# Loading order, row normalisation, query rows and two small VectorE operations of an attention and feed-forward kernel

### What is the reference?

```
xn = layernorm(x)                          # x: 4 x 1024 x 256
q  = rope(rmsnorm(xn @ Wq + bq))           # 16 heads of 128
lk, lv = rope(rmsnorm(xn @ Wlk + blk)), xn @ Wlv + blv
w  = softmax over 4 rows of (xn @ Wcmp + bcmp)
entries = weighted sums of 4 rows          # 256 entries
ck, cv = rope(rmsnorm(entries @ Wk + bk)), entries @ Wv + bv
sparse = softmax over the 8 largest of q.ck (masked) @ cv
         # p = e / max(sum(e), 1e-9)
local  = softmax of q.lk in a window of 128 @ lv
s = ((sparse + local) * 0.5) @ Wo + bo
g = silu(fwht(silu(xn @ W1.T) * (xn @ W3.T)) @ W2.T)
out = x + s * g
```

### What was edited?

The first rows are loaded with only the small constants and the logit weights beside them; all other loads are issued once these rows have landed. W1 and W3 come in two quarters and a half, and the small parameters and tables in pieces. VectorE normalises three row tiles, ScalarE five. The queries' rows, formed before by TensorE with two diagonal matrices, are formed by a scaled copy on ScalarE and multiply-adds on VectorE. The shift writes six strided elements instead of two; the guard is a maximum over pairs beside a constant, and the factor 2 moves into the values. Warm-up products are split up.

```diff
-("keep", P), ("next", P)
+("keep", 1), ("next", 1)
...
+            sp.dma_start(sml[:, 0:logit], small[:, 0:logit]).then_inc(wcmp_in, 16)
+            sp.wait_ge(x_in[0], 16)
             load_weights(0, 1)
             load_rows(1)
...
+            load_up(0)
             sp.dma_start(c_spread, spread).then_inc(spread_in, 16)
             load_weights(0, 0)
+            load_up(1)
...
+            load_up(2)
             load_weights(0, 2)
...
+            def normalise_rows(n):          # ScalarE, tiles (6, 7), then (0, 1, 2)
+                act.wait_ge(ln_shift, n + 1)
+                for t in BY_ACT[n]:
+                    act.activation(xrow[:, t, :], xrow[:, t, :], ACT.Identity, bias=lnn[:, t:t + 1],
+                                   scale=lnr[:, t:t + 1]).then_inc(xa_rows, 1)
+            def queries_kept(k):
+                act.wait_ge(xtl_done, k + 1)
+                act.activation(xqf[:, k, :], SC[k][:, :], ACT.Copy, scale=cst("keep")).then_inc(xqk_done, 1)
...
-                dve.tensor_scalar(nm[:, i, :], st[:, i, 0:9:8], 0.1 * NEG, nrq[:, q % QB, h:h + 1], ALU.max,
+                two_threes = st[:, i, :].rearrange("p (a b) -> p a b", a=2)[:, :, 0:3]
+                three_twos = nm[:, i, :].rearrange("p (a b) -> p a b", a=3)[:, :, 0:2]
+                dve.tensor_scalar(three_twos, two_threes, 0.1 * NEG, nrq[:, q % QB, h:h + 1], ALU.max,
                                   ALU.mult).then_inc(max_done, 1)
...
-                dve.tensor_scalar(den[:, i, :], den[:, i, :], DEN_MIN, 2.0, ALU.max, ALU.mult).then_inc(den_done, 1)
+                dve.tensor_reduce(larger[:, i, :], den[:, i, :, :], AX.X, ALU.max).then_inc(den_done, 1)
...
+            def queries_next(k):            # VectorE: xqf = xqf + next * following rows
...
             row_statistics(0)
-            normalise_rows(0)
-            row_statistics(1)
+            row_shifts(0)
+            normalise_rows()
+            row_logits(0, 5)
             for n in range(KC + 1):
                 rows_low(n)
-            normalise_rows(1)
-            row_logits(0, 4)
-            queries_low(0)
+            row_statistics(1)
+            for k in range(KC):
+                queries_next(k)
+            row_shifts(1)
             add_bias(0)
-            queries_low(1)
-            row_logits(4, 5)
+            row_logits(5, NT)
             add_bias(1)
-            row_logits(5, NT)
...
             keep_warm(WARM, J[2])           # WARM: 22 before, 20 after
+            pe.wait_ge(x_in[0], 16)
+            keep_warm(4, J[2])
+            pe.wait_ge(ln_stats, len(GROUPS[0]))
+            keep_warm(3, J[2])
+            pe.wait_ge(ln_rstd, 1)
+            keep_warm(3, J[2])
             pe.wait_ge(consts_in, 16)
             key_rows()                      # now row tile by row tile
-            query_rows()
             keep_warm(6, J[2])
```

More of the change, by code:

```diff
@@ L68, in layout @@
     return out, at
-SM, SM_COLS = layout((("kw", D), ("qw", D), ("kws", ROT), ("qws", ROT), ("wcmp", HID), ("bcmp", 1), ("bk", D),
+SM, SM_COLS = layout((("wcmp", HID), ("bcmp", 1), ("kw", D), ("kws", ROT), ("qw", D), ("qws", ROT), ("bk", D),
                       ("wkv", KC * 2 * D), ("bv", D), ("bo", HID), ("bvt", NH), ("qwt", 1), ("kwt", 1)))
-CS, CS_COLS = layout((("ident", P), ("keep", P), ("next", P), ("group", CT), ("had", P), ("natural", C // P * C)))
+CS, CS_COLS = layout((("ident", P), ("keep", 1), ("next", 1), ("group", CT), ("had", P), ("natural", C // P * C)))
 BF, BF_COLS = layout((("ident", P), ("mask_l", 2 * 2 * P), ("mask_s", MS[QT])))
@@ L120 @@
 WO_STEPS = (7, 20, 38, 52)
-WARM = 22
+WARM = 20
 def timetable():
@@ L227, in program @@
         lns, lnm, lnr = sb("lns", [P, NT, 6], F32), sb("lnm", [P, NT, 2], F32), sb("lnr", [P, NT], F32)
+        lnn = sb("lnn", [P, NT], F32)
         early, _ = layout((("x", NT * HID), ("dot", 2 * HID), ("bd", NT * CT), ("ent", KC * C), ("lw", RATIO * NT),
@@ L255, in program @@
         marked = sb("marked", [P, 2, C], F32)
-        st = sb("st", [P, 2, 10], F32)
-        nm = sb("nm", [P, 2, 2], F32)
-        den, rden = sb("den", [P, 2, 2], F32), sb("rden", [P, 4, 2], F32)
+        st = sb("st", [P, 2, 16], F32)
+        nm = sb("nm", [P, 2, 9], F32)
+        den, rden = sb("den", [P, 2, 2, 2], F32), sb("rden", [P, 4, 2], F32)
+        larger = sb("larger", [P, 2, 2], F32)
         prob = sb("prob", [P, 4, W], F32)
@@ L275, in cst @@
             return cs[rows, a:b]
-        ident, keep, following = cst("ident"), cst("keep"), cst("next")
+        ident = cst("ident")
         natural = cst("natural").rearrange("p (e c) -> p e c", e=ET)
@@ L302, in program @@
         w2_in, wo_in, xr_in, o_out = sem("w2_in"), sem("wo_in"), sem("xr_in"), sem("o_out")
-        stage_in = [sem("stage_in%d" % i) for i in range(2)]
+        stage_in = [sem("stage_in%d" % i) for i in range(6)]
         set_done, tabk_ready, tabq_ready = sem("set_done"), sem("tabk_ready"), sem("tabq_ready")
+        small_set = sem("small_set")
         had_step, had_done = sem("had_step"), sem("had_done")
@@ L314, in program @@
         xt_done, xth_done, xtl_done = sem("xt_done"), sem("xth_done"), sem("xtl_done")
-        xqt_done, xqh_done, xqf_done, xql_done = sem("xqt_done"), sem("xqh_done"), sem("xqf_done"), sem("xql_done")
+        ln_shift, xa_rows = sem("ln_shift"), sem("xa_rows")
+        xqk_done, xqh_done, xqf_done, xql_done = sem("xqk_done"), sem("xqh_done"), sem("xqf_done"), sem("xql_done")
+        wcmp_in, kw_in, tabq_in = sem("wcmp_in"), sem("kw_in"), sem("tabq_in")
         lg_done, lt_done, c_step, lw_sub, lw_exp, lw_done, wt_done, bd_done, ent_done, ent_copied = (
@@ L364, in program @@
         GROUPS = ((3, 4, 5, 6, 7), (0, 1, 2))
-        QUERY_BANK = (SC[2], X)
+        BY_DVE, BY_ACT = (3, 4, 5), ((6, 7), (0, 1, 2))
         def key_rows_bank(n):
@@ L411, in load_bias, with load_up @@
                 sp.dma_start(qkb_in[:, a, :], qkb[g * P:g * P + P, a * W:a * W + W]).then_inc(b_in[a], 16)
-            late, had = SM["wkv"][0], CS["had"][0]
+            def load_up(part):
+                cols = (slice(0, FF // 4), slice(FF // 4, FF // 2), slice(FF // 2, FF))[part]
+                for n, src in enumerate((w1t, w3t)):
+                    sp.dma_start((w1f, w3f)[n][:, :, cols],
+                                 src.rearrange("p (k f) -> p k f", k=KC)[:, :, cols]).then_inc(stage_in[2 * part + n], 16)
+            late, had, logit, keys_end = SM["wkv"][0], CS["had"][0], SM["kw"][0], SM["qw"][0]
+            tab_end = TAB_Q * 3 * HALF
             load_rows(0)
             sp.dma_start(cs[:, 0:had], consts[:, 0:had]).then_inc(consts_in, 16)
+            sp.dma_start(sml[:, 0:logit], small[:, 0:logit]).then_inc(wcmp_in, 16)
+            sp.wait_ge(x_in[0], 16)
             load_weights(0, 1)
             load_rows(1)
-            sp.dma_start(sml[:, 0:late], small[:, 0:late]).then_inc(small_in, 16)
             load_bias(0, 1)
-            sp.dma_start(scrap("tables"), tables).then_inc(tables_in, 16)
-            for n, src in enumerate((w1t, w3t)):
-                sp.dma_start(stg[n][:, :], src).then_inc(stage_in[n], 16)
+            sp.dma_start(sml[:, logit:keys_end], small[:, logit:keys_end]).then_inc(kw_in, 16)
+            sp.dma_start(scrap("tables")[:, 0:tab_end], tables[:, 0:tab_end]).then_inc(tables_in, 16)
+            load_up(0)
             sp.dma_start(c_spread, spread).then_inc(spread_in, 16)
             load_weights(0, 0)
+            load_up(1)
+            sp.dma_start(sml[:, keys_end:late], small[:, keys_end:late]).then_inc(small_in, 16)
+            sp.dma_start(scrap("tables")[:, tab_end:], tables[:, tab_end:]).then_inc(tabq_in, 16)
             load_bias(0, 0)
@@ L572, in _ @@
             pool.memset(prob[:, :, :], 0.0).then_inc(set_done, 1)
+            pool.memset(st[:, :, :], 0.0).then_inc(small_set, 1)
+            pool.memset(den[:, :, :, :], DEN_MIN).then_inc(small_set, 1)
             for k in range(KC):
@@ L575, in _ @@
             pool.wait_ge(tables_in, 16)
-            pool.wait_ge(small_in, 16)
+            pool.wait_ge(kw_in, 16)
             rope_tables(TAB_K, 0, KT + ET, "kw", "kws", tabk_ready)
@@ L583, in _ @@
                 weights_low(0, 0, k)
+            pool.wait_ge(tabq_in, 16)
+            pool.wait_ge(small_in, 16)
             rope_tables(TAB_Q, TAB_Q, QT, "qw", "qws", tabq_ready)
@@ L639, in v_rows @@
                 act.activation(vf[:, j, :, :].rearrange("p h d -> p (h d)"), bank_of(VAL, n)[:, :],
-                               ACT.Copy).then_inc(v_done, 1)
+                               ACT.Copy, scale=0.5).then_inc(v_done, 1)
             def factors(n):
@@ L687, in exps @@
                                scale=rq[:, q % QB, h:h + 1])
-                act.activation(prob[:, h, C:W], sloc[:, i, :], EXP, bias=nm[:, i, 1:2],
-                               scale=rq[:, q % QB, h:h + 1], accum_out=den[:, i, 1:2]).then_inc(exp_done, 1)
```

(80 more changed lines are left out.)

### What did one profiled run look like?

One profiled execution on the slowest core, in us unless ns is written; L12 is line 12 of the kernel. 1 busy time (PEld: TensorE's weight loads), 2 busy tenths in 40 slices (PEclk: granted clock), 3 DMA queues, 4 the chain that ended last, 5 costly groups with the idle time before them and its releaser, 6 DMA issues.

```text
span 323.0 us, 7080 instructions; the slowest of 8 cores (318.3 to 323.0 us)
## 1 busy us (share of the span) xinstructions
PE 298.5 (92%) x2202; PEld 238.7 (74%) x2202; DVE 246.8 (76%) x881; ACT 240.6 (74%) x632; POOL 210.6 (65%) x295
## 2 busy tenths in 40 slices
PE   8399978889998999999989899989999999999986
PEld 8388864657875878786768677657888777998774
DVE  0887546879997788779998999968798859776553
ACT  1245545799899798989797797978987769686660
POOL 2227524978887474649989999968877556551360
PEclk9899998999999999999999999999999999999999
DMA  6996260212300020006200200020000000000000
GB/s 145 307 318 228 67 260 1 66 35 67 94 5 3 0 68 0 17 19 229 67 2 0 69 0 31 13 91 1 0 2 3 0 2 1 3 0 19 0 19 32
DMA packets 6565, 18.45 MB, mean 57 GB/s; under 512 B 608, under 2 KB 2784, under 8 KB 6016
## 3 DMA queue, kind: packets, MB, share of 16 engines
q1 hardware_dynamic: 6528, 18.00, 18.0%
HBM read 17.48 MB, written 0.52 MB: 56 GB/s over the span
## 4 chain that ended last, share of the span: by engine, by line
PE 64%; DVE 20%; ACT 6%; issue 5%; POOL 3%; DMA 2%; DVEq 0%; POOLq 0%; ACTq 0%
PE proj L1215 23%; PE context L1302 10%; PE score L1215 7%; PE turn L1284 4%; PE proj L1427 4%; PE proj L1416 4%; DVE den L990 3%; PE proj L1252 3%; DMA wof<-x 2%; DVE ss L910 2%; DVE y L905 2%; DVE ctx_f L951 2%; DVE nm L977 1%; DVE prob L984 1%; PE proj L1391 1%
## 5 line engine op out<-in xcount | busy, mean ns | idle before, releaser
L481 POOL TENSOR_TENSOR y<-rot 128x256 f32<-128x256 f32 x36 | 26.4, 732 | 45.6 <-ACT sq L630 44.4
L759 ACT ACTIVATE pt<-turn 128x512 f32<-128x512 f32 (+1 forms) x61 | 32.9, 540 | 23.4 <-PE turn L1284 23.4
L473 POOL TENSOR_TENSOR rot<-y,tabc 128x256 f32<-128x256 f32 x36 | 26.2, 729 | 19.3 <-DVE y L905 14.9
L1302 PE MATMUL context<-pt,vf 128*128 128x128 f32 x252 | 38.4, 275 | 0.0
L688 ACT ACTIVATE prob<-sloc,nm,rq 128x256 f32<-128x256 f32 x64 | 38.2, 596 | 0.0
L500 POOL TENSOR_SCALAR prob<-prob,rden 128x256 f32<-128x256 f32 x64 | 30.9, 482 | 8.6 <-DVE rden L994 8.6
L1284 PE MATMUL turn<-cs,prob 128*128 128x128 f32 x215 | 33.6, 273 | 0.6 <-ACT pt L759 0.5
L461 POOL TENSOR_TENSOR wcl<-wst,wch 128x512 f16<-128x512 f32 x24 | 27.8, 1163 | 8.4 <-ACT wch L623 8.4
L1302 PEld LDWEIGHTS context<-pt,vf 128*128 128x128 f32 x252 | 33.2, 192 | 0.0
L1302 PE MATMUL context<-pt,cvf 128*128 128x128 f32 x190 | 32.0, 277 | 1.0 <-ACT pt L759 1.0
L1215 PE MATMUL proj<-wch,xnh 128*128 128x512 f16 x80 | 30.8, 385 | 1.5 <-DVE y L905 0.8
(11 more groups left out here) (182 smaller groups left out, 907.6 us busy)
## 6 DMA issues: line engine op xcount, KB each, us to landing
wst<-wqkv SPq DMA_DIRECT2D x12, 512.0 KB, 3.8
qkb_in<-qkb SPq DMA_DIRECT2D x8, 256.0 KB, 3.2
wof<-wo SPq DMA_DIRECT2D x1, 2048.0 KB, 8.2
stage<-w1t SPq DMA_DIRECT2D x1, 1024.0 KB, 15.5
stage<-w3t SPq DMA_DIRECT2D x1, 1024.0 KB, 17.0
stage<-w2t SPq DMA_DIRECT2D x1, 1024.0 KB, 6.5
wof<-x SPq DMA_DIRECT2D x1, 640.0 KB, 7.0
w2f<-tables SPq DMA_DIRECT2D x1, 528.0 KB, 12.9
```

The lines of the kernel that those rows point to most:

```text
L759: act.activation(pt[:, i, 0:cols], turned_bank(m)[:, 0:cols], ACT.Copy).then_inc(pt_ready, 1)
L1302: ins = pe.matmul(to[:, h * P:h * P + P], v, pt[:, i, cols], start=(n == 0), stop=(n == len(jobs) - 1))
```

### How long did it take before?

| what | us |
|---|---|
| median of 3 runs (324.89 to 325.7) | 325.03 |
| the profiled execution | 324.81 |
| its span on the slowest core | 323.0 |
| TensorE, VectorE, ScalarE, GpSimd busy | 298.5, 246.8, 240.6, 210.6 |
| TensorE busy, 0 to 60 us | 50.4 of 60 |
| TensorE busy, 60 to 300 us | 230.2 of 240 |
| TensorE busy, 300 to 323 us | 18.0 of 23 |
| granted TensorE clock, 10 to 20 us (share of full speed) | 0.83 |
| share of the chain that ended last: TensorE, VectorE | 64%, 20% |

### What happened to the run time?

The edit saved 1.1% of the run time.

The changed kernel takes 0.9889 of the time of the kernel before, 95% interval 0.9869 to 0.9908: 3.6 of 325.3 us. The forecast was 11.5 us, so the direction was right and the size was not.

What follows compares the result with a forecast made beforehand. The prediction took TensorE to set the end, busy 230.2 of the 240 us between 60 and 300 us, with dependent chains at start and tail. Sum: 325.0 - 6.5 - 4.5 - 0.5 = 313.5 us, range 308.5 to 318.5.

Steps and rivals of the forecast that it cites:

- 0.5 in the tail: Tail: two of the small operations (shift, guard) lie on the chain of dependent work, so their shortening gives 0.5 us.
- The rows land about 2 us sooner: Start: with the queue almost to themselves the first rows, whose landing took 6.98 us, land about 2 us sooner.
- A net 6.5 us off the first projection: Start: the first projection, at 21.88 us before, comes a net 6.5 us sooner after gains and added work.
- 1.3 for the normalisation: Start, VectorE: three normalisations instead of five save 1.3 us.
- 1 for warm-up products: Start: new warm-up products cost about 1 us, set against the gains.
- 1.75 for five logit reductions: Start, VectorE: five logit reductions of 0.35 us each stand ahead of xnl, set against the gains.
- The queries' rows off TensorE give 4 us: Start, TensorE: without the queries' products the first projection can follow its data directly, which gives 4 us.
- The whole start moves by that: Start: the whole start moves by the net 6.5 us taken off the first projection.
- W1 and W3 in quarters let the feed-forward products follow at once: Start: W1 and W3 loaded in quarters let feed-forward products follow at once, so the 6.5 us carries through.
- The forecast's rival: Start: key weights issued later push every later load back by 3.4 us; 328 us, chance of slower 0.03.
- Shift and guard come near the reciprocal: Steady part, VectorE: 427 and 454 ns fall near the reciprocal's 151 ns, 37 us less VectorE work in all.
- TensorE uses 4.5 of its 9.8 idle us: Steady part, 60 to 300 us: TensorE regains about 4.5 of 9.8 idle us; some waits hang on ScalarE and GpSimd.

### Why was the prediction right in direction and wrong in size?

The main cause of the outcome, 3.6 us of 325.3 (ratio 0.9889), is that most of what the change frees doesn't arrive. The first projection starts 5.1 us sooner, but the first of the 64 tiles only 1.8 us, at 61.3 instead of 63.1 us (means over the cores whose clock was undisturbed), mainly because TensorE's clock falls on work that counts. And 29.8 us less VectorE work make the steady part of 64 tiles only 1.4 us shorter. The forecast had 6.5 and 4.5 us there, and 0.5 in the tail, which gave nothing: 10.7 us from the last tile to the end before, 10.9 after.

**The rows land about 2 us sooner.** They came 0.8 us sooner on the mean of the cores, 6.0 instead of 6.8 us. The forecast read one core whose rows had landed late, at 7.75 us; four of the eight had them by 5.64. That the key weights are issued later did no visible harm: on a typical core the first projection started 0.1 us behind the rows' low parts.

**A net 6.5 us off the first projection.** It was 5.1 us on the mean, 20.5 to 15.3. The forecast's own terms don't add up to 6.5: 2 for the rows, 1.3 for the normalisation and 4 for the queries' products, less 1 for warm-up products and 1.75 for five logit reductions, are 4.6. That 5.1 lies near either number is partly luck, for the terms were off by more: the rows gave 0.8, and the queries' products 1.2 (below).

**The queries' rows off TensorE give 4 us.** Wrong in size. With these products put back on TensorE and the rest of the change kept, the first projection moved by 1.2 us. The other 3.9 of the 5.1 us came without this part: from the sooner rows, from transposes that need fewer normalised tiles and start at 10.4 instead of 12.6 us, and from a list of products on TensorE that took 6.1 instead of 7.9 us because the clock no longer fell in it. The forecast read the 4 us between the rows' low parts and the first projection as the price of the queries' products, and a part of it was the clock. The kernel was slower than before with them put back, 1.007 of its time, but through ScalarE's copies and VectorE's low parts that held up the logits, in an order of work that neither kernel has.

**The whole start moves by that.** This is the step that failed. Of the 5.1 us 1.8 arrive at the first tile. First, 1.7 us are lost between the first projection and the first feed-forward product. TensorE without the queries' products stood idle for 2.2 to 3.5 us before the first projection, and on all eight cores its granted clock fell to half (1.2 GHz) at 14.3 to 16.6 us, so that the first two projections took 4.07 us instead of 2.59 on one core. Before, that fall lay ahead of the first projection, under the transposes and the queries' products. With ten more warm-up products in that gap no core fell before 22 us, and the first tile came at 59.7 instead of 61.3 us, of which 0.7 us were there at the products of the entries. Second, 0.3 us are lost between the feed-forward product and the entries: even without a fall the pace between 10 and 24 us is partly VectorE's, whose list had taken on five logit reductions and the queries' rows. Third, 1.3 us are lost between the entries' products and the first tile. Between 30 and 38 us the clock fell to half on six of eight cores, where none had fallen before; of the four of these that can be compared, three took 32.3 us for this stretch and one, which fell again later, 35.1, instead of 30.7. Filling a later gap of 1 us didn't take this fall away, and one core fell there after 11 us of unbroken work, so why it comes is open.

**W1 and W3 in quarters let the feed-forward products follow at once.** They do in the changed kernel, on every compared core. But once the fill had removed the first fall, three of eight cores waited 1.0, 1.7 and 2.8 us for the first quarter of W3, up to 22.4 us. So the next limit behind the clock is this load. The forecast's rival, later loads that hold up the start, is not seen in the compared cores of the changed kernel, and is seen right behind it.

**Shift and guard come near the reciprocal.** Right: 200 and 152 ns against means of 427 and 454 before. The old ones had a median of 210 and 270 ns but reached 1.77 and 2.13 us; the long shift that was looked at ended with an operation of GpSimd. VectorE lost 29.8 us of busy time, where 37 were forecast.

**TensorE uses 4.5 of its 9.8 idle us.** This step failed too: of its 10.25 idle us in the steady part TensorE used 0.4, and the whole part shrank by 1.4 us, 1.0 of it as shorter busy time, for which the forecast had no term and which no run explains. With the old operations put back the part grew by 1.5 us. Four of VectorE's waits, on ScalarE and TensorE, took up 22 of its 30 free us. With 11.6 us of TensorE's products left out the part shrank by 5.3 us, and the small operations were then worth 2.3 us. So neither engine bounds it alone: by these runs TensorE's time is worth about half and VectorE's a twentieth. That the rest hangs on the loop through all four engines fits the waits, but no run lightened ScalarE or GpSimd to show it.

### What carries over to other kernels?

Idle time of the busiest engine isn't what a faster helper returns: ask for each wait what the helper itself waited for, since 30 us less VectorE work bought 1.4 us here. When work is taken off TensorE ahead of a wait, look at the clock behind it: the freed time became a gap, and the clock fell on work that counts; ten useless products in the gap gave 0.7 us at the entries' products and 1.6 at the first tile, and showed the next limit, a load that three cores then waited for. A wait behind a queue of products isn't the price of those products when the queue ran at half clock. And take the landing time of a load from all cores, not from the slowest.

### What did the runs show of the hardware that was not expected?

A VectorE operation on two elements per row took from 0.155 to 2.13 us, and a long one, of 1.09 us, ended with GpSimd's operation beside it; six elements in strided pieces, or a reduction of four to two, never took over 0.211 us. An idle gap of TensorE of 2 to 3.5 us was followed by half clock before 22 us on 24 of 32 cores and not on the other eight. And the clock also fell during uninterrupted products: near 33 us on six of eight cores of one kernel and on none of another that ran the same products there, and in one run at 31.5 us on a core whose TensorE had been busy for 11.00 of the 11 us before 31 us. So a fall need not follow directly on idle time.
